# Pairwise interaction tower on 8 cores: the pair matrices in one load and 14 small ones, gathers issued without waits

## What was changed

The waits between gathers go: GpSimd issues all 16 one after the other. The pair matrices come in 15 loads: the first again holds the 28 blocks of stages 1 and 2, and the others 12, 16, 20, 16, 20, 20, 16, 12, 12, 15, 16, 16, 17 and 12 blocks (384 to 640 KB, 3 to 5 KB for each of 128 partitions). Load c is issued when slot c - 1 has landed. The biases follow load 4 instead of load 3. The order of the jobs and all arithmetic stay.

```diff
-LOAD_FROM_STAGE = (1, 3, 5, 7)
-LOADS = [min(j for j in range(len(JOBS)) if JOBS[j].stage >= t) for t in LOAD_FROM_STAGE] + [len(JOBS)]
-
-LOAD_AFTER_SLOT = (None, 0, 3, 7)
-BIAS_AFTER = 3
-
-GATHERS_AT_ONCE = 4
+LOAD_BLOCKS, LOAD_MOST = 14, 20
+LOADS = [0]
+for _j in range(1, len(JOBS)):
+    if JOBS[_j].stage > 2 and (FIRST[_j] - FIRST[LOADS[-1]] >= LOAD_BLOCKS
+                               or FIRST[_j + 1] - FIRST[LOADS[-1]] > LOAD_MOST):
+        LOADS.append(_j)
+LOADS.append(len(JOBS))
+assert len(LOADS) - 2 <= SLOTS
+BIAS_AFTER = 4
...
                     if c:
-                        sp.wait_ge(slot_in[LOAD_AFTER_SLOT[c]], 16)
+                        sp.wait_ge(slot_in[c - 1], 16)
...
                 for s in range(SLOTS):
-                    if s >= GATHERS_AT_ONCE:
-                        pool.wait_ge(slot_in[s - GATHERS_AT_ONCE], 16)
                     pool.indirect_dma_start(
```

## The program it belongs to

```python
e = jnp.stack([tbl_0[ids[:, 0]], ..., tbl_31[ids[:, 31]]], axis=1)   # 512 x 32 x 64
row_idx, col_idx = np.triu_indices(32, k=1)
p = e[:, row_idx, :]
q = e[:, col_idx, :]
z = jnp.einsum('bpe,fpe,bpf->bp', p, kernel, q)                        # 512 x 496
h = jnp.concatenate([z, dense_ctx], axis=1)                            # 512 x 512
h = jnp.maximum(h @ W_top1 + b_top1, 0.0)                              # 512 x 512
h = jnp.maximum(h @ W_top2 + b_top2, 0.0)                              # 512 x 256
y = h @ W_top3                                                         # 512 x 1
```

## The kernel as it stood

| | before |
|---|---|
| time, median of 3 runs | 64.09 us (63.37 to 65.78) |
| time of the profiled execution | 63.25 us |
| its span, slowest core | 60.9 us (cores 57.2 to 60.9) |
| PE, DVE, ACT, POOL busy | 32.1, 29.1, 24.7, 30.8 us |
| DMA | 10.48 MB; the queue of the loads 9.89 MB, that of the gathers 0.53 MB |
| chain that ended last | PE 40%, DMA 28%, DVE 14%, issue 8%, ACT 6% |
| the gathers in the chain | 25% of the span |

### Its profile

One profiled execution on the slowest core, in us unless ns is written; L12 is line 12 of the kernel. 1 busy time (PEld: TensorE's weight loads), 2 busy tenths in 40 slices (PEclk: granted clock), 3 DMA queues, 4 the chain that ended last, 5 costly groups with the idle time before them and its releaser, 6 DMA issues.

```text
span 60.9 us, 1037 instructions; the slowest of 8 cores (57.2 to 60.9 us)
## 1 busy us (share of the span) xinstructions
PE 32.1 (53%) x337; PEld 18.5 (30%) x337; DVE 29.1 (48%) x63; ACT 24.7 (41%) x178; POOL 30.8 (51%) x46
## 2 busy tenths in 40 slices
PE   0000006700000276149969208999968999996950
PEld 0000014600000140123742005526433484785920
DVE  0110000440000003602999992899999999996110
ACT  5310003050000010550574099709999789491110
POOL 1088818870006146051466698598589769560000
PEclk9999999999999999999999997559999999999999
DMA  0769720899999897999998989920000000000000
GB/s 0 63 121 221 294 47 0 280 355 276 260 330 317 256 328 261 355 316 306 346 329 303 352 282 370 386 106 0 0 0 0 16 0 0 0 0 0 0 11 0
DMA packets 1529, 10.48 MB, mean 172 GB/s; under 512 B 499, under 2 KB 627, under 8 KB 1012
## 3 DMA queue, kind: packets, MB, share of 16 engines
q1 hardware_dynamic: 1012, 9.89, 50.8%
q0 software_dynamic: 512, 0.53, 4.5%
HBM read 10.41 MB, written 0.00 MB: 171 GB/s over the span
## 4 chain that ended last, share of the span: by engine, by line
PE 40%; DMA 28%; DVE 14%; issue 8%; ACT 6%; DVEq 0%
PE product L334 25%; DMA x<-tables,rows_sb 25%; ACT weighted L456 5%; DVE weighted L514 5%; PE tower_ps L399 4%; DVE z L532 4%; PE product L399 3%; DMA ids_sb<-ids 3%; DVE weighted L518 2%; PE product L437 2%; DVE weighted L498 1%; PE turned L326 1%; PE product L384 1%; PE turned L380 1%; ACT x_t L449 1%
## 5 line engine op out<-in xcount | busy, mean ns | idle before, releaser
L304 POOL DMA_INDIRECT x<-tables,rows_sb x16 | 15.2, 951 | 19.0 <-DMA x<-tables,rows_sb 14.6
L456 ACT ACTIVATE weighted<-weighted 128x64 f32<-128x64 f32 x81 | 19.5, 244 | 11.8 <-DVE weighted L514 6.4
L334 PE MATMUL product<-k_sb,x_t 64*64 64x64 f32 (+6 forms) x232 | 20.7, 492 | 6.0 <-ACT x_t L449 5.2
L514 DVE TENSOR_TENSOR weighted<-product,x 128x768 f32<-128x768 f32 (+3 forms) x17 | 15.8, 937 | 5.0 <-PE product L334 4.7
L456 ACT ACTIVATION_READ_ACCUMULATOR weighted<-weighted 128x1 f32 x81 | 15.3, 189 | 0.0
L334 PEld LDWEIGHTS product<-k_sb,x_t 64*64 64x64 f32 x232 | 9.5, 170 | 11.9 <-issue 9.0
L312 POOL TENSOR_TENSOR weighted<-weighted 128x256 f32<-128x256 f32 (+3 forms) x13 | 9.5, 734 | 3.2 <-DVE weighted L514 3.2
L326 PE MATMUL turned<-cst,x 128*128 128x128 f32 x4 | 1.6, 388 | 18.1 <-issue 9.1
L518 DVE TENSOR_TENSOR weighted<-product,x 128x512 f32<-128x512 f32 (+1 forms) x2 | 1.9, 958 | 17.9 <-PE product L334 17.9
L532 DVE TENSOR_REDUCE z<-weighted 128x4 f32<-128x256 f32 (+8 forms) x25 | 8.9, 374 | 0.1
L449 ACT ACTIVATE x_t<-turned 128x128 f32<-128x128 f32 x4 | 1.1, 278 | 15.3 <-PE turned L326 15.3
(11 more groups left out here) (31 smaller groups left out, 14.3 us busy)
## 6 DMA issues: line engine op xcount, KB each, us to landing
k_sb<-pairs SPq DMA_DIRECT2D x1, 3040.0 KB
k_sb<-pairs SPq DMA_DIRECT2D x1, 2048.0 KB, 12.0
k_sb<-pairs SPq DMA_DIRECT2D x1, 1952.0 KB, 11.5
tower_sb<-tower SPq DMA_DIRECT2D x1, 1632.0 KB, 15.2
k_sb<-pairs SPq DMA_DIRECT2D x1, 896.0 KB, 6.9
x<-tables,rows_sb POOLq DMA_INDIRECT x16, 7.9
cst<-small SPq DMA_DIRECT2D x1, 68.0 KB, 3.1
ids_sb<-ids SPq DMA_DIRECT2D x1, 16.0 KB, 1.7
```

What stands on the lines that cost most here:

```text
L304: pool.indirect_dma_start(x[:, s, :], None, tables, bass.IndirectOffsetOnAxis(ap=rows_sb[:, s:s + 1].bitcast(U32), axis=0),).then_inc(slot ...
L334: return pe.matmul(product[c * ROWS:(c + 1) * ROWS, j % NP, r * BANK + col * EMB:r * BANK + (col + n) * EMB], x_t[rows, slot // 2, half * ...
L456: op = act.activation(weighted[:, b, :], weighted[:, b, :], ACT.Copy, accum_out=z[:, Z_FIRST + b:Z_FIRST + b + 1])
L514: op = dve.tensor_tensor(own.rearrange("p (r n) e -> p r (n e)", r=2), sets[:, :, 0:n * EMB], others.unsqueeze(1).broadcast_to([P, 2, n * ...
```

## Measured

The edit cost 7.1% of the run time.

| | before | after |
|---|---|---|
| time, median | 64.94 us (63.37 to 66.44) | 68.38 us (68.08 to 69.08) |
| ratio to before | | 1.0715, 95% interval 1.0551 to 1.0878 |
| span, slowest core | 60.9 us (core 5) | 66.1 us (core 5) |
| spans of cores 0 to 3 | 57.2, 60.6, 60.0, 57.2 us | 57.1, 59.1, 60.4, 58.2 us |
| spans of cores 4 to 7 | 58.4, 60.9, 57.5, 59.6 us | 61.0, 66.1, 63.5, 66.1 us |

The account below looks back on a forecast made before the run. The prediction took the arrival of the embedding rows to bound the kernel up to 21 us. Third transpose 8 us earlier, 0.5 us given back: 64.1 - 8 + 0.5 = 56.6 us, range 54.3 to 60.0 us.

Parts of the forecast that it names:

- From there to the end the chain is computation, and I expect it to move as a block.: From the third transpose's start to the span's end: 40 us of computation, expected to move earlier as one block.
- The landing of the sixth gather: Sixth gather, issued at about 9.0 us, lands at 12.5 to 13.5 us; third transpose moves from 20.95 to about 13 us.
- nearly empty queues of 8 to 12 us: DMA while the sixth gather is in flight: queues nearly empty from 8 to 12 us, so it lands at 12.5 to 13.5 us.
- shorter rows: Loads beside the sixth gather: rows of 3 to 5 KB instead of 16 KB, helping it land at 12.5 to 13.5 us.
- Gathers follow each other 1.21 us apart.: GpSimd's issue without waits: gathers 1.21 us apart, from the first at 2.97 us to the sixth at about 9.0 us.
- The tower weights land near 40 us, 0.5 us given back.: Late loads: 10.48 MB at 315 GB/s need 33 us, so tower weights land near 40 us, costing 0.5 us.
- The way to a slower kernel: Gathers and small loads share DMA badly, late slots land no earlier, bandwidth falls: about 66 us; slower by over 2%, chance 0.04.

## Looking back

### Why the prediction was wrong

The prediction was 56.6 us (54.3 to 60.0), faster with a chance of 0.91; the kernel takes 68.38 us, 1.0715 times what it took before.

**The main cause** is GpSimd's unbroken stream of gathers. While GpSimd issues gathers back to back, and up to 3.6 us after it stops, the signal that TensorE has finished a piece can reach VectorE and ScalarE very late, on the four cores of one die; such a delay is called a hold here. On the slowest core TensorE's third transpose, the first that needs the fifth and sixth gathers, started at 15.80 us and ScalarE's copy of it at 25.74 us; before, these were 0.48 us apart. With the waits between gathers taken out alone, and the loads as before, the kernel took 68.38 us (ratio to the kernel before 1.0596, interval 1.0254 to 1.0938); with the waits put back alone and the small loads kept, 63.38 us (ratio 0.9882, 0.9798 to 0.9967). With no load in flight beside the later gathers the same hold appeared (transpose 11.52 us, copy 25.71 us). With a single wait in the middle of the stream it split into two shorter ones, and the kernel took 64.76 us, beside 62.96 us for one execution of the kernel before. What in the stream delays the signal, no run shows.

**"From there to the end the chain is computation, and I expect it to move as a block."** The prediction said this of everything behind the start of the third transpose, and it is the step that failed. The work did move as a block with ScalarE's copy of that transpose: from the copy to the last transpose of z, the matrix of the pair sums, it took 34.05 us before and 33.46 us after. But the copy did not move with the transpose: the transpose came 5.15 us earlier, the time between the two starts grew from 0.48 to 9.94 us, and the copy came 4.3 us later. The prediction took the handover from TensorE to ScalarE as free because the slowest core's trace showed it so. Another core's trace before had the warning. The timeline of core 1 before shows the end of a burst of four gathers, and a VectorE instruction whose matmuls had last started at 11.72 us and for which VectorE was free from 12.7 us on:

```profile
12.00 0.69 DVE L518 TENSOR_TENSOR weighted<-product,x 128x512 f32<-128x512 f32 x1 [7.53 <-PE product L334]
...
12.80 0.94 POOL L304 DMA_INDIRECT x<-tables,rows_sb  x1 [0.27 <-issue]
15.08 0.42 DVE L505 TENSOR_TENSOR weighted<-product,x 128x256 f32<-128x256 f32 x1 [2.39 <-remote]
```

VectorE waits 2.39 us for a releaser that isn't named, until 1.34 us after the burst's end (13.74 us). Before, this cost nothing, as the next transpose came only at 20.24 us. The waits between gathers had kept the bursts short; the change took them out.

**The landing of the sixth gather,** put at 12.5 to 13.5 us, which was to bring the third transpose 8 us forward. Mis-sized. The third transpose, which waits for it, started at 15.8 to 18.7 us on the eight cores (mean 17.3 us) where it had started at 16.3 to 20.95 us (mean 18.5 us): 1.2 us gained on average, 5.15 us on the slowest core. Two terms were off. First, the "nearly empty queues of 8 to 12 us". Their 83 GB/s was a mean on core 5 over a stretch in which the 2,048 KB load, issued at 8.70 us, had not begun to move: 0 GB/s from 9 to 11 us, 295 GB/s from 11 to 12 us. After the change slots 0 to 3 still land together with the first load, so the next four small loads, 12 + 16 + 20 + 16 = 64 blocks or 2,048 KB, are all issued between 7.93 and 9.68 us on the slowest core and fill the queues as the single 2,048 KB load had done; the DMA moved 263 GB/s in 8 to 12 us. With all loads behind the first kept back until the last gather had landed, the transpose started at 11.5 to 12.0 us, so the loads cost it 4 to 7 us. Second, shorter rows helped little: against the mean start of 18.5 us before, it was 17.4 us with small loads and the waits between gathers kept, and 17.8 us with the waits taken out and the large loads kept. The early issue, the part that did the harm, was worth at most a microsecond there.

The Trainium skill, "DMA: Bandwidth & Descriptors", section "Queues, rings and completion order", says that each DMA engine takes turns between the queues it has work for, a packet at a time. The trace agrees that a gather isn't put behind all the loads issued before it: on core 0 after the change the sixth gather, issued at 9.34 us, landed at 15.90 us, and the fourth small load, issued at 9.24 us, landed at 17.77 us. The measured starts above show the gather delayed by 4 to 7 us all the same.

**"Gathers follow each other 1.21 us apart."** Right: on the slowest core the sixth was issued at 9.15 us and the sixteenth at 21.29 us.

**"The tower weights land near 40 us, 0.5 us given back."** They landed at 40.1 us on the slowest core, as forecast, but TensorE came to the tower later than forecast, and the chain shows no wait for a load, so the half microsecond was not spent there.

**The way to a slower kernel** that the prediction named was gathers and small loads that share the DMA badly, so that slots land no earlier and bandwidth falls. It was priced at 66 us, near the result, but that is luck, as the reason was another: the third transpose, which waits for the sixth gather, started earlier on average, and the bandwidth fell little (295 GB/s in 12 to 20 us, against 315). Cores without holds hint at what the change would be worth without them: after, these are cores 0 to 3 with a mean span of 58.7 us; before, they were cores 4 to 7 with 59.1 us (and cores 0 to 3, with their short holds, took 58.75 us). So even without the harm the forecast gain of 7.5 us would have been missed.

A smaller part of the loss, 1.5 us, lies in the tail of the slowest core, where the granted clock was 0.52 from 60 us on; the sixteen matmuls of the second layer took 1.93 us there and 1.06 us before. Part of it may be a shift: before, the clock of that core was at the lower level from 37.4 to 40.8 us, inside the work that took 0.6 us less after the change. No run here isolates why the clock fell in these stretches.

### What to carry to other kernels

A wait that paces GpSimd's gathers can protect handovers between other engines, so before taking it out look at every core's trace for late starts with an unnamed releaser beside a burst of issues. Measure the parts of a change one by one: here the small loads alone gave a ratio of 0.988 and the free gathers alone 1.060. Where loads are chained to landings, ask when those landings come; four small loads released at the same moment are one large load again.

### What the runs showed of the hardware

- Back-to-back indirect gathers, one every 1.21 us, delayed the handover from TensorE to VectorE and ScalarE by up to 14 us (last matmul of the second product started at 11.37 us, VectorE at 25.70 us), with the DMA 99% busy, and as long with it 14% busy (transpose 11.52 us, copy 25.71 us).
- In each trace the holds sat on the four cores of one die, and not always the same one: cores 0 to 3 before and in all four experiments, cores 4 to 7 in the changed kernel. Why one die, no run shows.
- A hold does not wait for the gathers to land: on core 5 of the changed kernel it ended at 25.70 us, 3.5 us after the last issue (22.23 us) and before the last gather landed (28.2 us). No run separates GpSimd's work of issuing a gather from what the gather does on the DMA engines.
- DMA increments did reach the engines that waited for them during a hold: on core 5 SyncE issued a load at 15.72 us on slot 5, and TensorE's transpose on the same slot started at 15.80 us. VectorE's results reached ScalarE too (12.51 to 13.23 us). Only what came from TensorE was seen to be late.
- The traces of the cores with holds lack many records of DMA increments: about half of some 547 on cores 5 and 7 of the changed kernel, none on cores 0 to 3. Between 8 and 24 us core 5 has 55 such records and core 0 has 266. TensorE's increment for the third transpose is recorded, at 25.71 us. The matmuls' ends in the profile are modelled, so whether the matmuls ended late or their increments arrived late stays open.
- Spans and clocks were recorded in the executions that were timed, so it also stays open whether the recording has a part in the holds, and whether an unrecorded kernel would lose as much.
- The Trainium skill, "SBUF — State Buffer", section "Who interferes with whom", has VectorE and GpSimd share one port pair under an exclusive lock, while ScalarE waits for nobody. A lock of that kind doesn't explain this hold: ScalarE's copy was held as long as VectorE's product, and VectorE ran nothing between 13.20 and 25.70 us.
